# Keys spread through DRAM, maxima turned as bf16, output turned by its used columns, in a two-layer cross-attention kernel

**Profiler page.** The page is one execution under the profiler, slowest core; times in us unless marked ns, Lnnn a source line. Parts: engine busy times, 40 slices in busy tenths (PEclk is TensorE's granted clock), DMA queues, the critical chain, the costliest instruction groups (busy, mean ns, idle before and its releaser), DMA issues. The chain is left out here.

```text
span 319.8 us, 6721 instructions; the slowest of 8 cores (316.3 to 319.8 us)
## 1 busy us (share of the span) xinstructions
PE 271.1 (85%) x2308; PEld 153.0 (48%) x2308; DVE 240.1 (75%) x571; ACT 190.3 (60%) x397; POOL 145.1 (45%) x195
## 2 busy tenths in 40 slices
PE   5697599999999999999998829764789898989994
PEld 5364265656546555564654525321663357433331
DVE  1896878989989998898996964799659336765463
ACT  1273467776787777678675536996120874354542
POOL 8366464880898628933041311654320002017552
PEclk9799789999999999999997985999599999999999
DMA  6947417427375343523301000000003000000000
GB/s 156 282 124 187 134 36 236 120 70 202 98 239 129 100 134 123 171 85 101 99 4 52 3 0 0 0 1 1 2 1 99 3 2 0 2 0 0 2 2 33
DMA packets 24420, 24.26 MB, mean 76 GB/s; under 512 B 3665, under 2 KB 22418, under 8 KB 24002
## 3 DMA queue, kind: packets, MB, share of 16 engines
q1 hardware_dynamic: 23280, 19.62, 22.0%
q0 software_dynamic: 528, 3.34, 2.8%
q10 hardware_dynamic: 578, 0.86, 1.0%
HBM read 16.33 MB, written 7.34 MB: 74 GB/s over the span
## 5 line engine op out<-in xcount | busy, mean ns | idle before, releaser
L822 DVE TENSOR_REDUCE M<-PS 128x8 f32<-128x1024 f32 x72 | 87.4, 1219 | 8.3 <-PE PS L532 6.3
L711 ACT ACTIVATE PT<-PS 128x512 f32<-128x512 f32 x144 | 82.5, 602 | 15.3 <-PE PS L551 14.5
L551 PE MATMUL PS<-QDW,KPB 97*128 97x512 f16 x144 | 55.4, 394 | 2.8 <-DMA QDW<-MT 2.2
L575 PE MATMUL PS<-PT,VR 128*25 128x128 f32 x1152 | 40.4, 283 | 0.0
L575 PEld LDWEIGHTS PS<-PT,VR 128*25 128x25 f32 x1152 | 29.9, 106 | 7.6 <-issue 4.0
L532 PE MATMUL PS<-KD,HL 32*128 32x512 f16 x144 | 28.7, 390 | 5.3 <-DVE KD L801 3.5
L1446 POOL TENSOR_TENSOR HLE<-HE,HH 128x512 f16<-128x512 f32 x15 | 17.3, 1154 | 29.0 <-ACT HH L1558 28.9
L982 PE MATMUL PS<-onesf 128*128 128x128 f32 x164 | 28.4, 323 | 2.0 <-DVE onesf L970 1.1
L722 ACT COPY OT<-PS 128x256 f32<-128x256 f32 x36 | 13.4, 373 | 25.1 <-PE PS L575 25.1
L409 POOL TENSOR_TENSOR NWT<-MV,CONST 128x4 f32<-128x4 f32 x14 | 2.8, 200 | 55.3 <-DVE MV L784 27.9
L982 PEld LDWEIGHTS PS<-onesf 128*128 128x128 f32 x164 | 24.8, 230 | 4.5 <-issue 3.3
(11 more groups left out here) (222 smaller groups left out, 592.7 us busy)
## 6 DMA issues: line engine op xcount, KB each, us to landing
k_scratch<-HL SPq DMA_DIRECT2D x27, 128.0 KB, 2.7
KPB<-k_scratch SPq DMA_DIRECT2D x9, 384.0 KB
q_scratch<-HL SPq DMA_DIRECT2D x27, 128.0 KB, 3.0
QDW<-q_scratch SPq DMA_DIRECT2D x36, 96.0 KB
w_raw<-in_w POOLq DMA_DIRECT2D x3, 1024.0 KB, 6.4
CX<-in_ctxT SPq DMA_DIRECT2D x9, 256.0 KB, 3.6
X<-in_x SPq DMA_DIRECT2D x8, 256.0 KB, 6.4
packed<-in_packed ACTq DMA_DIRECT2D x1, 581.0 KB
```

The lines of the kernel that those rows point to most:

```text
L551: nc.tensor.matmul(bank[2 + g % 2], KP[u][0:MROW + 1, g, tok], QD[u][0:MROW + 1, g, :, tok], start=first, stop=True).then_inc(st_mm, 1)
L575: ins = nc.tensor.matmul(bank[4][32 * c:32 * c + VS, half * S:(half + 1) * S], values[:, start:start + VS], PT[:, b % 2, n // HG, n % HG * ...
L711: nc.scalar.activation(PT[:, b % 2, g, :], bank[2 + g % 2], ACT.Exp, scale=SCALE).then_inc(exped, 1)
L822: nc.vector.tensor_reduce(M[:, b % 2, 2 * HG * half:2 * HG * (half + 1)], PS[:, at:at + 1024].rearrange("p (h t) -> p h t", t=S), AX.X, AL ...
```

**Timings so far.**

| | us |
|---|---|
| median of 3 runs (lowest, highest) | 321.6 (321.28, 321.72) |
| the profiled execution's own time | 321.57 |
| its span, slowest core (all cores) | 319.8 (316.3 to 319.8) |
| PE busy in the span | 271.1 |
| VectorE (DVE) busy in the span | 240.1 |
| ScalarE (ACT) busy in the span | 190.3 |
| PE busy from 80 to 160 us (four windows of 20) | 19.13 + 19.02 + 19.26 + 18.81 |
| DVE busy from 80 to 160 us (the same) | 18.55 + 18.58 + 17.82 + 18.05 |
| granted TensorE clock from 80 to 160 us | 1.00 in all four |

**Task.**

```python
x = x + L0_xattn(layernorm(x), ctx, ctx, Wq, bq, Wk, bk, Wv, bv, Wo, bo)
x = x + L0_ffn(layernorm(x), ...)        # fake-quantised with one scale over all of x
x = x + L1_xattn(layernorm(x), ctx, ctx, Wq, Wk, Wv, bv, Wo, bo)   # with a mask
x = x + L1_moe(layernorm(x), ...)        # 16 experts, top 4, and one shared

def L0_xattn(q, k, v, ...):
    qh, kh, vh = heads(q @ Wq.T + bq), heads(k @ Wk.T + bk), heads(v @ Wv.T + bv)
    scores = einsum('bhqd,bhkd->bhqk', qh, kh) / sqrt(8)
    out = einsum('bhqk,bhkd->bhqd', softmax(scores), vh)
    return merge(out) @ Wo.T + bo
```

**Change tried.**

- `KD` of chunks 4 to 8 is no longer made by VectorE. One DMA stores the chunk's keys (128 KB) into the non-zero blocks of a DRAM scratch, and one DMA loads the whole spread tile (512 KB) from it. The zeros of the scratch are put there once, by storing the `KD` tiles of chunks 2 and 3 (512 KB each).
- `M` is bf16, and it is turned by a matmul with the bf16 identity in place of a float32 transpose. The identity is loaded with the early loads.
- The result of the value product is turned by a float32 matmul whose moving operand is the identity's 72 used columns in place of all 128, for each half; VectorE reads the packed result.
- From step 0 on, the low half of a piece is made in the step after, behind the reduction of the first half.

```diff
+        used_rows = identf.rearrange("p (c j v) -> p c j v", j=2, v=HV)[:, :, :, 0:VW]
...
+        def kd_diagonal(scratch):
+            return bass.AP(tensor=scratch.tensor, offset=scratch.offset,
+                           ap=[[DK * HG * CT + CT, NG * HG], [HG * CT, DK], [1, CT]])
+        def kd_whole(scratch):
+            return bass.AP(tensor=scratch.tensor, offset=scratch.offset,
+                           ap=[[KD_GROUP, NG], [HG * CT, R], [1, HG * CT]])
...
+        BY_DMA = 4
+        KD_GROUP = HG * (DK * HG * CT + CT)
...
-                M = osb("M", [P, 2, H])
+                M = osb("M", [P, 2, H], BF16)
...
+                def spread_done(eng, c):
+                    if c < BY_DMA:
+                        eng.wait_ge(spread, c + 1)
+                    else:
+                        eng.wait_ge(diag_in[c % 2], 16 * ((c - BY_DMA) // 2 + 1))
...
+                        def store_spread(c):
+                            sp.wait_ge(spread, c + 1)
+                            sp.dma_start(kd_whole(kd_scratch[c % 2]), KD[:, c % 2, :, :]).then_inc(diag_out, 16)
+                        def store_diagonal(c):
+                            sp.wait_ge(kept, order[c, K_PIECE] + 1)
+                            sp.wait_ge(diag_out, 16 * (c - 2))
+                            if c - 2 >= BY_DMA:
+                                spread_done(sp, c - 2)
+                            sp.dma_start(kd_diagonal(kd_scratch[c % 2]), HL[:, c % 2, k_hi, :]).then_inc(diag_out, 16)
+                        def load_spread(c):
+                            sp.wait_ge(diag_out, 16 * (c - 1))
+                            sp.wait_ge(s_mm, 2 * (c - 1) * CB)
+                            sp.dma_start(KD[:, c % 2, :, :], kd_whole(kd_scratch[c % 2])).then_inc(diag_in[c % 2], 16)
...
                             if alive(s - 1):
                                 store_maxima(s - 1)
+                            for c in range(2, chunks + 1 if first else 0):
+                                if c < BY_DMA and s == 4 * c - 2:
+                                    store_spread(c)
+                                if c >= BY_DMA and s == 4 * c - 4:
+                                    store_diagonal(c)
+                                if c >= BY_DMA and s == 4 * c - 3:
+                                    load_spread(c)
...
-                                pe.wait_ge(spread, c + 1)
+                                spread_done(pe, c)
...
+                            if first and b == 0:
+                                pe.wait_ge(clips_in, 16 * len(clip_loads))
-                            nc.tensor.transpose(bank[6][0:H, 0:S], M[:, b % 2, :], identf).then_inc(m_turned, 1)
+                            nc.tensor.matmul(bank[6][0:H, 0:S], M[:, b % 2, :], identb, start=True,
+                                             stop=True).then_inc(m_turned, 1)
...
-                                ins = nc.tensor.transpose(bank[6][:, half * S:(half + 1) * S],
-                                                          OT[:, b % 2, half * S:(half + 1) * S], identf)
+                                ins = nc.tensor.matmul(bank[6][:, half * NP * VW:(half + 1) * NP * VW],
+                                                       OT[:, b % 2, half * S:(half + 1) * S], used_rows,
+                                                       start=True, stop=True)
...
-            out = bank[6][:, 0:2 * S].rearrange("p (h v) -> p h v", v=HV)
+            out = bank[6][:, 0:H * VW].rearrange("p (h v) -> p h v", v=VW)
...
                             if alive(s):
                                 maxima(s, 0)
+                            for c, p in at_step.get(s - 1, []) if s > 0 else []:
+                                if (c, p) in low_order:
+                                    make_low(c, p)
...
-                            for c in range(chunks + 1 if first else 0):
+                            for c in range(BY_DMA if first else 0):
                                 if s == (4 * c - 4 if c > 1 else (-8, TL)[c]):
                                     spread_k(c)
-                            for c, p in at_step.get(s, []):
+                            for c, p in at_step.get(s, []) if s < 0 else []:
                                 if (c, p) in low_order:
                                     make_low(c, p)
...
-        later_loads = [(packedb[:, :], consts["packedb"]), (GW[:, :], w["gate_w"]),
+        later_loads = [(packedb[:, P:], consts["packedb"][:, P:]), (GW[:, :], w["gate_w"]),
...
+        clip_loads.append((identb, consts["packedb"][:, 0:P]))
...
+        kd_scratch = [nc.dram_tensor(f"kd_scratch{u}", [NG * HG * (DK * HG + 1), CT], F16, kind="Internal").ap() for u in range(2)]
```

More of the change, by code:

```diff
@@ L272, in layer @@
                     spread, last_root = sem("k_spread"), sem("last_root")
+                    diag_in = [sem(f"k_diagonal_loaded{u}") for u in range(2)]
+                    diag_out = sem("k_diagonal_stored")
                     stored_k = [sem(f"k_stored{u}") for u in range(2)]
@@ L391, in _ @@
                             sp.wait_ge(prob_in[u], 16 * (NPROB * (chunks // 2) + 1))
+                            spread_done(sp, chunks)
                     @block.gpsimd
@@ L690, in keep_piece @@
                                         act.wait_ge(stored_k[u], 48 * (c // 2))
-                                        act.wait_ge(spread, c - 1)
+                                        spread_done(act, c - 2)
                                     else:
```

**Outcome.** The edit cost 7.4% of the run time.

The changed kernel takes 345.25 us (four runs, 344.93 to 346.35) where the kernel before takes 321.44 us (four runs): 1.074 times as long, with a 95% interval of 1.069 to 1.078. It is slower by about 24 us; the forecast was faster by 10.

The account below looks back on a forecast made before the run. VectorE was taken to pace the step, TensorE close behind. VectorE's savings (5.5 and up to 8.8) came to about 14 us, TensorE's (0.3 a batch, 32 batches) to about 10; the smaller held: 311.5 us, range 307.5 to 317.5.

Parts of the forecast that it names:

- The loads have three steps, some 12 us, before they are needed, so I hold this unlikely: First layer's attention: the 512 KB loads start three steps, some 12 us, before use, so delays from them were held unlikely.
- The way to end slower: 512 KB transfers delay maxima rows, or TensorE waits for a low half: about 324 us; chance of slower 0.08.
- 4.7 us a batch: First layer's attention, steady stretch from 80 to 160 us: 34 half-batch reductions run, so a batch takes about 4.7 us.
- 56 of 128 columns go: 0.17 us: TensorE's turning of the output, 0.38 us a batch, loses 56 of 128 columns and so saves 0.17 us a batch.
- One of 128 should take about 0.1 us: TensorE's turning of the maxima, 0.27 us, becomes a 16-bit matmul of 128 columns, estimated at about 0.1 us.
- Up to 8.8 us: VectorE's low halves wait 0.55 us each for ScalarE; made a step later, some 16 give up to 8.8 us.
- 5.5 us: VectorE's masked copies for five chunks in the steady stretch cost 5.5 us, saved by giving five chunks to DMA.

**Why the prediction was wrong.**

The main cause of the loss: the stores and loads of the spread keys KD run on four of the 16 DMA engines, since the outermost dimension of their DRAM side counts four. While such a load is alone, the DMA share is 0.23 to 0.32, four of its packets are in flight and the rate is about 100 GB/s, so that 512 KB take some 7 us, and over 15 where other loads come on top. The maxima rows wait with it: of two rows issued while a load ran, 12 of 16 packets each moved 1.2 to 1.3 us later and the other four only when the load was ending. TensorE waits for them, 13.5 us for the rows and 6.8 us for the keys from 40 to 180 us (14.5 and 6.4 on the average of eight cores). With the same bytes and the transfers cut into pieces of 32 rows, the kernel took 323.23 us, and with one transfer of 128 rows 323.69 us in a single run, against 345.25: some 22 of the 24 us. With four pieces whose outermost dimension counts four again, it took 335.80 us. The Trainium skill, page "DMA: Bandwidth & Descriptors", section "Rules for kernel authors", says that an outermost dimension below 16 confines a DMA to at most that many engines; the share of a quarter here, and of up to 0.78 with 128 rows, agree with that.

- **"The loads have three steps, some 12 us, before they are needed, so I hold this unlikely": the step that failed.** The way to end slower was named, with its mechanism (maxima rows delayed by the 512 KB) and 324 us. But the transfer was set aside without a cost: no rate was set to it. At the 100 GB/s of four engines 512 KB take at least 5 us alone, 7.4 as measured, and a load issued at 135.93 us was used at 151.52, 15.6 us later. TensorE stood ready for it after 9.6 us; the 12 us were not kept either (at the prediction's own 4.7 us a batch, three steps would be 14). The mechanism stood in the diff's access pattern, in its first pair. One detail was off: the shared queue, which the prediction held responsible, is a small part. With the transfers issued from ScalarE's queue the rows' waits fell from 14.5 to 9.4 us on the average of the cores, those for the keys rose from 6.4 to 8.2, and the time was still 342.49 us.
- **No price was set on what a stall does to the clock.** In the longest one TensorE idled 6 us and its granted clock fell from 1.00 to 0.50; the next product with the values took 1.97 us instead of 1.08.
- **"56 of 128 columns go: 0.17 us" a batch from the output's turn: wrong in sign.** A float32 transpose is one instruction, a float32 matmul two, each with a weight load. Two transposes of 128 columns took 0.38 us a batch, four instructions of 72 columns 0.57. With KD left to VectorE, the kernel took 320.03 us with this turn and 317.88 with the transposes: about 2 us lost (their intervals just overlap), where 0.17 us for each of 32 batches, over 5, were counted as won.
- **"One of 128 should take about 0.1 us", for turning the maxima: mis-sized.** The bf16 matmul of 128 columns took 0.22 us where the transpose took 0.27. A quarter of the columns did not make it a quarter of the 0.39 us of a matmul with 512.
- **"Up to 8.8 us" from the low halves' waits: the waits went, the time mostly did not.** They fell from 4.4 us to 0.0 in 80 us. Together with the bf16 maxima that gave 3 us (317.88 against 320.93). In that run VectorE waits for the turned output (2.5 us in the same stretch) and TensorE for VectorE's division (3.9 us). Some of VectorE's copies for KD also moved into the time in which GpSimd splits the expert weights, and ended only with it: 504 ns on average instead of 342, and from 40 us on this cost 0.8 to 4.2 us more on a core, 2.5 on the average of the eight. How much of the time each of these takes back was not tried.
- **"5.5 us" from taking the masked copies off VectorE: not won even with good transfers.** With pieces of 32 rows, at 323.23 us, the DMA way is about 3 us slower than the copies (320.03; 1.0067 and 0.9977 times the kernel before, and the intervals do not meet). TensorE's remaining waits for maxima rows, 5.9 us there on the average of the cores against 0.3, are where a trace shows it; which of the added transfers causes them was not tried.

Still open: on four engines, the kernel takes about 9 us more with one DMA than with four DMAs of a quarter (345.25 against 335.80). With 32 or 128 rows outermost no such difference was seen. The traces show a shorter load with four (6.0 us from the first packet to the last, against 7.4 where it is almost alone) and shorter waits for the keys (4.3 against 6.4 us on the average of the cores), not why.

**What to carry to other kernels.**

Read the outermost dimension of the DRAM side of every DMA before its size: with 4 there, 512 KB took 7 us in this kernel, with 32 or 128 two to three. Set a rate to the transfer before you call its lead long enough, and look at the DMA share in a window where it is alone. Ask also what else is in flight then; a transfer that is needed late can still hold up one that is needed at once. And before cutting columns of a float32 turn, count its instructions: a transpose and a matmul of the same shape are not the same work.

**What was not expected of the hardware.**

- A DMA that spreads over 16 packets can be held up by one that fills four engines: 12 of the 16 packets of a 4 KB row passed a 512 KB load 1.2 us after issue, and the last four moved when it was ending, some 5 us later.
- Moving that load to another issuing queue helped the rows only in part: the waits for them from 40 to 180 us fell from 14.5 to 9.4 us on the average of eight cores, those for the load itself rose from 6.4 to 8.2, and the kernel was about as slow (342.49 against 345.25 us).
- A copy of VectorE from SBUF to SBUF (16-bit, 128x512) that takes 0.32 to 0.36 us can take 1.9: on all eight cores of the two runs with KD by VectorE, copies that began while a 4.3 us TENSOR_TENSOR of GpSimd ran ended about 0.15 us after it.
- A float32 matmul with 72 moving columns took 262 ns per instruction, one of 128 columns 274 ns (ends of matmuls are modelled): at these widths the columns hardly count.
